# Expert stages of a transformer-like chain: shared tiles first, whole-tile weight residuals on GpSimd, the residual x added by TensorE

## The chip, the cores and the metric

One Trainium2 chip, all 8 cores. Each core runs the whole chain on one sequence of 256 tokens, with the same weights; no core talks to another. The metric is device time in microseconds (us) of the slowest core.

## The reference

x of a core is [256, 256] (tokens, features). Eight layers follow each other, each `x = x + layer(layernorm(x))`:

```
x = x + attention_alibi(LN(x))      # 16 heads                       stage a0
x = x + experts0(LN(x))             # 16 experts, top 4, gated       stage f01
x = x + retention(LN(x))            #                                stage rt
x = x + experts0(LN(x))             #                                stage f03
x = x + attention_slots(LN(x))      # 16 heads                       stage a1
x = x + experts1(LN(x))             # 8 experts, top 2               stage f15
x = x + selective_scan(LN(x))       #                                stage ss
x = x + experts1(LN(x))             #                                stage f17
```

The expert layers are

```
probs = softmax(h @ router.T);  share = the top k of probs (in experts0 divided by their sum), else 0
routed = sum over e of share[:, e] * ((silu(h @ gate_e) * (h @ up_e)) @ down_e)      # width 176 each
shared = (silu(h @ sh_gate) * (h @ sh_up)) @ sh_down                                 # width 704, or 352
experts0 = routed + sigmoid(h @ sh_gate_w) * shared;      experts1 = routed + shared
```

Everything is float32. The kernel gets it from reduced-precision products: each operand is split into a high part (type fp32r) and the rest, the residual, and three products are added (high·high, high·low, low·high).

## The kernel before

The code is written by hand: each stage is a block in which every engine runs its own list, ordered by semaphores; all engines meet at a barrier between stages. PSUM has eight banks of 2 KB for a partition.

**An expert stage** is `ffn_block`. All experts are laid side by side, so the hidden width is 16 × 176 + 704 = 3520 in experts0 and 8 × 176 + 352 = 1760 in experts1, cut into T = 28 and 14 tiles of 128 hidden features; the shared expert stands last. A tile's weights come in one DMA of 384 KB into a ring of 6 (`w`, in `ffn_inputs`): 512 columns of gate and up, 256 of down. For tile t:

- ScalarE casts the 512 gate and up columns to `gu_h` (`high_gate_up`, L683); GpSimd makes their residual `gu_l` (`low_gate_up`, helper L170). VectorE makes both parts of the 256 down columns (`split_down`, L760 and L762).
- TensorE multiplies them with x: `gate_up(t)`, 12 products of 128x256 into one of five banks `gu` (the fifth is `route`, which first serves the router). `AHEAD` = 4 tiles ahead of the down products.
- ScalarE takes silu (L689), VectorE multiplies by up (`activate`, L744). TensorE spreads the token's share of the tile's expert over the partitions by a product with a one-hot matrix (`broadcast`, L634), VectorE multiplies (`weigh`, L753): `hidden`. ScalarE casts it (L695), VectorE takes its residual (`low_hidden`, L767).
- TensorE adds six down products into the bank `out` (`project`).

**The router** runs at the stage's head: transposes of xn (L177), logits (L653), then on VectorE some twenty small operations on 128x32 numbers (L775 to L807): softmax, top k, and a split of the shares into three bf16 parts, `parts`. TensorE transposes these (L661). The gate of the shared expert is one more share, so every tile is weighed and needs the whole chain first.

The list of each engine sets the order. On ScalarE, round t of the loop is

```python
            for t in range(T):
                if t + BANKS < T:
                    high_gate_up(t + BANKS)
                if t + 1 < T:
                    high_hidden(t + 1)
                if t + AHEAD < T:
                    silu(t + AHEAD)
```

and on VectorE `weigh(t + 2)`, `low_hidden(t + 1)`, `split_down`, `activate(t + 4)`. GpSimd runs its residuals in order of t. SyncE loads tile t once both residuals of tile t − 6 are made.

**Ends.** Every stage ends with `dve_finish`: x += out (L152), statistics (L138, L141), variance (L143); GpSimd takes its power −0.5 (L158) and VectorE writes `xn` (L146). Meanwhile TensorE runs products that nothing reads (`pe_stay_busy`, L185), as it does at the head of several stages. The last stage adds x in halves (L834) and stores. In rt the last part is a gated pair of layers: gate products into three banks (L1002), down products (L1008) into rt_D; its inner sum `hh` is added to x on VectorE. In ss the last part is an output product into `b_rows` (L1908).

## Time and profile before

| | |
|---|---|
| median of 3 runs (range) | 783.34 us (782.69 to 786.13) |
| the profiled execution's own time | 771.75 us |
| its span, slowest core (all cores 760.7 to 769.8) | 769.8 us |
| TensorE busy (weight loads) | 691.7 us, 90% (591.1, 77%) |
| VectorE busy | 609.3 us, 79% |
| ScalarE busy | 450.5 us, 59% |
| GpSimd busy | 384.6 us, 50% |
| read from HBM | 79.20 MB, 103 GB/s over the span |

All rows below are of that core. PE is TensorE's multiplication, PEld its loading of weights, DVE is VectorE, ACT ScalarE, POOL GpSimd, SP SyncE. A row of the timeline gives start, duration, engine, line, operation, output<-inputs, shape and count, and in brackets how long the engine had been idle before it and what ended that. A DVE or POOL row's duration includes the time in which it has been issued and doesn't get through. An fp32 product shows as two records, one of fp32r as one. Names of buffers lack their stage's number (`f_gu` is any of the banks of any expert stage).

### The profile page before, as it was taken

To read this page: it belongs to the slowest core of one execution; us is meant where nothing else is said; L and a number is where in the kernel's file an instruction comes from. 1 tells how busy PE (TensorE), PEld (TensorE's weight loads), DVE (VectorE), ACT (ScalarE), POOL (GpSimd) and SP (SyncE) were. 2 spreads that over 40 slices of the span, in tenths; PEclk is the share of its full clock that TensorE was granted. 3 is DMA by queue.
4 is the path that set the end of the run, shared out by engine and by line. 5 is a ranking of instruction groups with operands and counts; after the bars stand their busy time and mean duration, and the time that the engine had idled before them with its cause. 6 is when DMAs were issued, how large, how long until landed. Compare 5 with 4: busy or idle time off the path is not lost. (4 is left out here: it accounts for less than half of the span.)

```text
span 769.8 us, 13383 instructions; the slowest of 8 cores (760.7 to 769.8 us)
## 1 busy us (share of the span) xinstructions
PE 691.7 (90%) x4466; PEld 591.1 (77%) x4466; DVE 609.3 (79%) x1194; ACT 450.5 (59%) x1125; POOL 384.6 (50%) x310
## 2 busy tenths in 40 slices
PE   4999989997989899879999998888489999999887
PEld 3888859995757799669999995875377887878687
DVE  3777669994724899767878785985799999999597
ACT  3655335552114455455666644437899999999253
POOL 2544134443113344355666634420388998989442
PEclk9899999999999899998999999999699999999999
DMA  7653015576200455701322500455433333432041
GB/s 207 170 145 112 2 42 145 164 198 202 85 1 12 126 169 150 241 1 35 104 70 89 184 14 0 146 149 152 113 87 106 97 106 100 104 103 69 1 140 39
DMA packets 31013, 80.45 MB, mean 105 GB/s; under 512 B 4465, under 2 KB 5873, under 8 KB 30594
## 3 DMA queue, kind: packets, MB, share of 16 engines
q1 hardware_dynamic: 30946, 79.60, 35.9%
q8 instruction: 37, 0.61, 0.3%
q14 instruction: 30, 0.25, 0.1%
HBM read 79.20 MB, written 0.39 MB: 103 GB/s over the span
## 5 line engine op out<-in xcount | busy, mean ns | idle before, releaser
L2017 POOL TENSOR_TENSOR ss_hc<-ss_state,ss_crow 128x1024 f32<-128x1024 f32 x64 | 149.0, 2356 | 46.7 <-DVE ss_state L2108 46.7
L170 POOL TENSOR_TENSOR f_gu_l<-ffn_inputs,f_gu_h 128x512 fp32r<-128x512 f32 x84 | 96.0, 1148 | 104.6 <-ACT f_gu_h L683 104.5
L2108 DVE TENSOR_TENSOR_SCAN ss_state<-ss_decay,ss_dbu 128x1024 f32<-128x1024 f32 x64 | 141.8, 2268 | 0.2
L1888 PE MATMUL ss_y<-ss_hc,ident 128*128 128x256 f32 x512 | 119.4, 384 | 6.8 <-DVE ss_rest L2047 5.8
L1888 PEld LDWEIGHTS ss_y<-ss_hc,ident 128*128 128x128 f32 x512 | 95.1, 192 | 19.2 <-issue 6.2
L1974 ACT ACTIVATE ss_decay<-ss_dt,ss_a_neg 128x256 f32<-128x256 f32 x256 | 106.2, 493 | 0.0
L163 PE MATMUL f_gu<-f_x_h,f_gu_h 128*128 128x256 f32 x280 | 79.9, 286 | 0.0
L164 PE MATMUL f_gu<-f_x_l,f_gu_h 128*128 128x256 f32 x280 | 79.3, 283 | 0.0
L165 PE MATMUL f_gu<-f_x_h,f_gu_l 128*128 128x256 f32 x280 | 79.1, 282 | 0.0
L170 POOL TENSOR_TENSOR a_w_l<-attn_inputs,a_w_h 128x512 fp32r<-128x512 f32 (+1 forms) x32 | 63.4, 1983 | 23.0 <-ACT a_w_h L1469 17.7
L683 ACT ACTIVATE f_gu_h<-ffn_inputs 128x512 fp32r<-128x512 f32 x84 | 51.4, 630 | 38.9 <-PEq L1750 15.1
L767 DVE TENSOR_TENSOR f_hidden_l<-f_hidden,f_hidden_h 128x256 fp32r<-128x256 f32 x84 | 68.4, 814 | 0.6
L1990 ACT ACTIVATE ss_scaled_u<-ss_uT,ss_bT 128x256 f32<-128x256 f32 x160 | 67.6, 493 | 0.0
L695 ACT ACTIVATE f_hidden_h<-f_hidden 128x256 fp32r<-128x256 f32 x84 | 35.1, 418 | 42.6 <-DVE f_hidden L753 42.2
L163 PE MATMUL f_out<-f_down_h,f_hidden_h 128*128 128x256 f32 x168 | 53.4, 318 | 6.7 <-DVE f_hidden_l L767 4.1
L689 ACT ACTIVATE f_act_g<-f_gu 128x256 f32<-128x256 f32 x70 | 26.7, 384 | 49.0 <-PE f_gu L165 48.6
L163 PEld LDWEIGHTS f_gu<-f_x_h,f_gu_h 128*128 128x128 f32 x280 | 53.8, 192 | 0.2
L164 PEld LDWEIGHTS f_gu<-f_x_l,f_gu_h 128*128 128x128 f32 x280 | 53.9, 192 | 0.0
L165 PEld LDWEIGHTS f_gu<-f_x_h,f_gu_l 128*128 128x128 f32 x280 | 53.8, 192 | 0.0
L1865 PE MATMUL ss_dbu<-ident,ss_scaled_u 128*128 128x128 f32 x320 | 42.8, 278 | 9.9 <-DVE ss_state L2108 9.5
L1865 PEld LDWEIGHTS ss_dbu<-ident,ss_scaled_u 128*128 128x128 f32 x320 | 36.1, 142 | 17.6 <-issue 11.1
L164 PE MATMUL f_out<-f_down_l,f_hidden_h 128*128 128x256 f32 x168 | 47.6, 283 | 0.0
(384 smaller groups left out, 1849.3 us busy)
## 6 DMA issues: line engine op xcount, KB each, us to landing
ffn_inputs<-in_f_w SPq DMA_DIRECT2D x84, 384.0 KB, 3.9
ss_crow<-ss_c_rows SPq DMA_DIRECT2D x64, 256.0 KB, 3.3
attn_inputs<-in_a_w SPq DMA_DIRECT2D x16, 640.0 KB, 4.2
attn_inputs<-in_a_w SPq DMA_DIRECT2D x16, 512.0 KB, 5.0
ffn_inputs<-in_f_hot SPq DMA_DIRECT2D x2, 896.0 KB, 11.4
attn_inputs<-in_rt_wqkvg SPq DMA_DIRECT2D x1, 1024.0 KB
attn_inputs<-in_rt_decay SPq DMA_DIRECT2D x1, 1024.0 KB, 11.9
ffn_inputs<-in_f_hot SPq DMA_DIRECT2D x2, 448.0 KB, 10.3
```

Source lines behind the costliest of these rows:

```text
L163: nc.tensor.matmul(bank, highs[0], highs[1], start=start, stop=False, **kw)
L164: nc.tensor.matmul(bank, highs[0], lows[1], start=False, stop=False, **kw)
L165: return nc.tensor.matmul(bank, lows[0], highs[1], start=False, stop=stop, **kw)
L170: return nc.gpsimd.tensor_tensor(low, value, high.bitcast(F32), ALU.subtract)
L683: nc.scalar.activation(gu_h[:, t % BANKS, :], w[:, t % RING, 0:GU], ACT.Copy).then_inc(gu_high, 1)
L767: nc.vector.tensor_tensor(hidden_l[:, t % HIDDEN, :], hidden[:, t % HIDDEN, :], hidden_h[:, t % HIDDEN, :].bitcast(F32), ALU.subtract).the ...
L1865: last = nc.tensor.transpose(dbu[k % SLOTS][:, i, kc, half * P:(half + 1) * P], scaled_u[:, turns(k) % 2, i, half, kc * P:(kc + 1) * P], s ...
L1888: last = nc.tensor.matmul(y[:, m, :], sh.ident[:, :], hc[:, k % DEEP, i, m, :], start=k == 0 and i == 0 and m == 0, stop=k == PAIRS - 1 an ...
L1974: last = nc.scalar.activation(decay[:, k % DEEP, i, m, :], dt[:, m, :], ACT.Exp, scale=a_neg[:, m, 2 * k + i:2 * k + i + 1])
L1990: last = nc.scalar.activation(scaled_u[:, turns(k) % 2, i, half, :], uT[:, half, :], ACT.Copy, scale=bT[:, half, 2 * k + i:2 * k + i + 1])
L2017: nc.gpsimd.tensor_tensor(hc[:, i, 0:n, :, :], state[:, i, 0:n, :, :], crow[:, k % CROWS, 0:n, :].rearrange("p (i a) t -> p i a t", a=1).b ...
L2108: nc.vector.tensor_tensor_scan(state[:, i, :, :, :].rearrange("p i k t -> p (i k t)"), decay[:, i, :, :, :].rearrange("p i k t -> p (i k t)"),
```

## The change

1. **Order of tiles.** The shared expert's tiles come first (`shared` = 6 of 28, 3 of 14); they are not weighed, so `broadcast` and `weigh` remain for 22 and 11 tiles. Its gate no longer goes through the shares: after the shared tiles VectorE does x += gate · out (L861), and the routed tiles start a new sum. The shares are transposed after `project(SHARED − 2)`, and TensorE waits for them a tile later.
2. **Splits of weights.** ScalarE casts all 768 columns of a tile, GpSimd makes the residual of all 768; `split_down` is gone. Seven slots for the parts.
3. **Order of casts** on ScalarE: in a round first hidden, then weights (tile t + 6), then silu. At the head a tiny Exp, then the first tile's cast; casts of the other tiles lie between those of the router and the silus. VectorE copies one half of xT, the residual of x is taken in halves.
4. **Banks.** Four gate-up banks, two banks for `out` (one per half of the tokens), router in the broadcast banks.
5. **Residual x.** In a0, a1, ss, f15 and f17 TensorE adds x (identity times x) into the output bank as its first product; in rt it adds x and hh, before the down products. Statistics are read from PSUM (in f01 and f03 from x, after an add per half), and ScalarE copies the sum to x after the variance. The fillers at the head of a0, a1 and the expert stages are gone or replaced by this product.

```diff
-def dve_finish(nc, sh, dve, chain, out, var_ready, rstd_ready):
-    chain.link(nc.vector.tensor_tensor(sh.x[:, :, :], sh.x[:, :, :], out, ALU.add))
-    dve_layer_norm(nc, sh, dve, chain, var_ready, rstd_ready)
+def pe_residual(nc, sh, out):
+    nc.tensor.matmul(out, sh.ident[:, :], sh.x[:, :, :], start=True, stop=False, skip_group_check=True)
+
+def act_finish(nc, sh, act, out, var_ready, x_taken):
+    act.wait_ge(var_ready, 1)
+    nc.scalar.activation(sh.x[:, :, :], out, ACT.Copy).then_inc(x_taken, 1)
...
-    BANKS, RING = 5, FFN_RING
-    DOWN = AHEAD + 1
+    BANKS, RING, SPLITS = 4, FFN_RING, 7
...
             for t in range(RING, T):
-                sp.wait_ge(down_low, t - RING + 1)
-                sp.wait_ge(gu_low, t - RING + 1)
+                sp.wait_ge(w_low, t - RING + 1)
...
             for t in range(AHEAD):
                 gate_up(t)
-            pe.wait_ge(parts_ready, 1)
-            for j in range(CT):
-                last = nc.tensor.transpose(turned[:, j * P:(j + 1) * P], parts[:, j, :], sh.identb[:, :])
-            last.then_inc(shares_banked, 1)
-            pe.wait_ge(shares_ready, 1)
...
             for t in range(T):
-                if t and t + AHEAD < T:
+                if t + AHEAD < T:
                     gate_up(t + AHEAD)
-                if t + 3 < T:
+                if t == SHARED - 1:
+                    pe.wait_ge(shares_ready, 1)
+                    pe.wait_ge(*loads.onehot_in)
+                    broadcast(SHARED)
+                    broadcast(SHARED + 1)
+                if t == SHARED:
+                    broadcast(SHARED + 2)
+                if t >= SHARED and t + 3 < T:
                     broadcast(t + 3)
                 project(t)
+                if t == SHARED - 2:
+                    pe.wait_ge(parts_ready, 1)
...
-                nc.scalar.activation(gu_h[:, t % BANKS, :], w[:, t % RING, 0:GU], ACT.Copy).then_inc(gu_high, 1)
+                nc.scalar.activation(w_h[:, t % SPLITS, :], w[:, t % RING, :], ACT.Copy).then_inc(w_high, 1)
...
+            nc.scalar.activation(warm[:, :], sh.minus_half[:, 0:1], ACT.Exp)
+            high(0)
...
             for t in range(T):
-                if t + BANKS < T:
-                    high_gate_up(t + BANKS)
-                if t + 1 < T:
+                if t and t + 1 < T:
                     high_hidden(t + 1)
+                if t + 6 < T:
+                    high(t + 6)
                 if t + AHEAD < T:
                     silu(t + AHEAD)
...
+                if gated and t == SHARED - 1:
+                    dve.wait_ge(down_done, SHARED)
+                    for j in range(CT):
+                        nc.vector.scalar_tensor_tensor(out=sh.x[:, j, :], in0=out[j][:, :], scalar=gate[:, j:j + 1],
+                                                       in1=sh.x[:, j, :], op0=ALU.mult, op1=ALU.add).then_inc(shared_added, 1)
...
+            for j in range(CT):
+                nc.tensor.matmul(E[:, j, 0:D], sh.ident[:, :], sh.x[:, j, :], start=True, stop=False, skip_group_check=True)
+                nc.tensor.matmul(E[:, j, 0:D], sh.ident[:, :], hh[:, j, :], start=False, stop=False, skip_group_check=True)
```

ScalarE in f01, a few rounds of the loop (`gu_h` or `w_h`: cast of weights; `hidden_h`: cast of hidden; `act_g`: silu). Before:

```order
L683 ACTIVATE f01_gu_h<-ffn_inputs 128x512
L695 ACTIVATE f01_hidden_h<-f01_hidden 128x256
L689 ACTIVATE f01_act_g<-f01_gu0 128x256
L683 ACTIVATE f01_gu_h<-ffn_inputs 128x512
L695 ACTIVATE f01_hidden_h<-f01_hidden 128x256
L689 ACTIVATE f01_act_g<-f01_gu1 128x256
```

With the change:

```order
L717 ACTIVATE f01_hidden_h<-f01_hidden 128x256
L705 ACTIVATE f01_w_h<-ffn_inputs 128x768
L711 ACTIVATE f01_act_g<-f01_gu0 128x256
L717 ACTIVATE f01_hidden_h<-f01_hidden 128x256
L705 ACTIVATE f01_w_h<-ffn_inputs 128x768
L711 ACTIVATE f01_act_g<-f01_gu1 128x256
```

The cast of hidden now stands directly behind the silu and ahead of the cast of weights, which has half as many columns again.

VectorE in an expert stage, from the splits of the shares to the first residuals of hidden. Before:

```order
L804 CAST f_parts<-f_share 128x2x17
L805 TENSOR_TENSOR f_left<-f_share,f_parts 128x34
L806 CAST f_parts<-f_left 128x2x17
L807 TENSOR_TENSOR f_parts<-f_left,f_parts 128x2x17
L744 TENSOR_TENSOR f_act_g<-f_act_g,f_gu 128x256
L811 COPY f_shares<-f_route 128x256
L744 TENSOR_TENSOR f_act_g<-f_act_g,f_gu 128x256
L753 TENSOR_TENSOR f_hidden<-f_act_g,f_bcast 128x256
```

With the change:

```order
L823 TENSOR_TENSOR f_share<-f_share,f_inv 128x32
L783 TENSOR_TENSOR f_hidden<-f_act_g,f_gu 128x256
L798 TENSOR_TENSOR f_hidden_l<-f_hidden,f_hidden_h 128x256
L783 TENSOR_TENSOR f_hidden<-f_act_g,f_gu 128x256
L826 CAST f_parts<-f_share 128x2x16
L827 TENSOR_TENSOR f_left<-f_share,f_parts 128x32
L828 CAST f_parts<-f_left 128x2x16
L829 TENSOR_TENSOR f_parts<-f_left,f_parts 128x2x16
L783 TENSOR_TENSOR f_hidden<-f_act_g,f_gu 128x256
L798 TENSOR_TENSOR f_hidden_l<-f_hidden,f_hidden_h 128x256
```

Hidden of the shared tiles now comes straight from the activation, and the router's operations lie between those of the first tiles.

TensorE at the end of rt (gate products, down products). Before:

```order
L1002 MATMUL rt_A<-rt_featT,attn_inputs 128x256 x4
L1002 MATMUL rt_B<-rt_featT,attn_inputs 128x256 x4
L1002 MATMUL rt_C<-rt_featT,attn_inputs 128x256 x4
L1008 MATMUL rt_D<-attn_inputs,rt_act_g 128x256 x6
L185 MATMUL rt_A<-xT,ident 128x512 x4
```

With the change:

```order
L1056 MATMUL rt_C<-rt_featT,attn_inputs 128x256 x4
L1060 MATMUL rt_D<-x,ident 128x256
L1061 MATMUL rt_D<-rt_hh,ident 128x256
L1060 MATMUL rt_D<-x,ident 128x256
L1061 MATMUL rt_D<-rt_hh,ident 128x256
L1065 MATMUL rt_D<-attn_inputs,rt_act_g 128x256 x6
```

Four products stand between the gate products and the down products.

## Rows read from the trace of the kernel before

**Rows 1.** Busy time by stretch, the stages f01 and f03.
```profile
core 2: us, PE busy (x) PEld busy (x) DVE busy (x) ACT busy (x) POOL busy (x), PEclk, DMA share, GB/s
102.90:183.60 80.70, 74.57 (x554) 68.01 (x554) 73.03 (x177) 39.80 (x90) 32.13 (x31) 0.98 0.56 158
243.20:323.20 80.00, 74.09 (x554) 68.35 (x554) 71.95 (x177) 40.71 (x91) 33.89 (x31) 0.96 0.56 167
```

**Rows 2.** Busy time by stretch, parts of f01 and f03.
```profile
112.00:120.00 8.00, 5.65 (x38) 5.23 (x38) 6.47 (x23) 2.58 (x7) 2.33 (x2) 0.79 0.12 44
120.00:175.00 55.00, 53.83 (x422) 50.83 (x421) 54.17 (x117) 28.97 (x66) 22.98 (x21) 1.00 0.68 186
...
252.00:260.00 8.00, 5.35 (x26) 4.87 (x27) 6.06 (x26) 2.87 (x7) 2.00 (x2) 0.61 0.12 45
```

**Rows 3.** Timeline of the middle of f01.
```profile
127.98 0.28 PE L634 MATMUL f_bcast<-f_shares,ffn_inputs 128*128 128x256 bf16 x1
...
152.59 0.28 PE L634 MATMUL f_bcast<-f_shares,ffn_inputs 128*128 128x256 bf16 x1
...
153.52 0.41 DVE L753 TENSOR_TENSOR f_hidden<-f_act_g,f_bcast 128x256 f32<-128x256 f32 x1
...
153.77 1.10 POOL L170 TENSOR_TENSOR f_gu_l<-ffn_inputs,f_gu_h 128x512 fp32r<-128x512 f32 x1 [1.45 <-ACT f_gu_h L683]
...
153.85 1.30 DVE L767 TENSOR_TENSOR f_hidden_l<-f_hidden,f_hidden_h 128x256 fp32r<-128x256 f32 x1
...
154.97 0.28 PE L634 MATMUL f_bcast<-f_shares,ffn_inputs 128*128 128x256 bf16 x1
...
169.76 0.28 PE L634 MATMUL f_bcast<-f_shares,ffn_inputs 128*128 128x256 bf16 x1
```

**Rows 4.** Two VectorE lines: shortest, median, longest in ns; first and last start.
```profile
L767 DVE TENSOR_TENSOR f_hidden_l<-f_hidden,f_hidden_h x84: 414/977/1323, 116.5 to 764.9; 128x256 fp32r<-128x256 f32 x84
...
L753 DVE TENSOR_TENSOR f_hidden<-f_act_g,f_bcast x84: 410/414/422, 115.2 to 764.0; 128x256 f32<-128x256 f32 x84
```

**Rows 5.** Timeline of the head of f01.
```profile
103.61 1.09 POOL L170 TENSOR_TENSOR f_gu_l<-ffn_inputs,f_gu_h 128x512 fp32r<-128x512 f32 x1 [0.35 <-ACT f_gu_h L683]
...
105.22 4.66 POOL L170 TENSOR_TENSOR f_gu_l<-ffn_inputs,f_gu_h 128x512 fp32r<-128x512 f32 x4 [0.52 <-ACT f_gu_h L683]
105.59 0.36 PE L163 MATMUL f_gu<-f_x_h,f_gu_h 128*128 128x256 f32 x1
...
107.75 1.18 DVE L760 CAST f_down_h<-ffn_inputs 128x256 fp32r<-128x256 f32 x1
...
113.96 0.13 PEld L661 LDWEIGHTS f_route<-identb,f_parts 128*128 128x128 bf16 x2 [2.58 <-DVE f_parts L807]
```

**Rows 6.** Timeline of the head of f03.
```profile
245.89 0.36 PE L163 MATMUL f_gu<-f_x_h,f_gu_h 128*128 128x256 f32 x1
...
247.02 1.28 ACT L705 ACT_TABLE_LOAD   x1
```

**Rows 7.** Forms of 1024 columns in a1: GpSimd's first residual, ScalarE's casts (sum, mean ns).
```profile
324.40 2.35 POOL L170 TENSOR_TENSOR a_w_l<-attn_inputs,a_w_h 128x1024 fp32r<-128x1024 f32 x1 [0.55 <-ACT a_w_h L1469]
...
L1469 ACT ACTIVATE a_w_h<-attn_inputs 128x1024 fp32r<-128x1024 f32 x16 | 16.8, 1053 | 5.6 <-PEq L578 5.6
```

**Rows 8.** Timeline, the final adds of f01, f03 and f17.
```profile
179.87 0.69 DVE L152 TENSOR_TENSOR x<-x,f_out 128x512 f32<-128x512 f32 x1 [1.33 <-PE f_out L165]
...
319.45 0.69 DVE L152 TENSOR_TENSOR x<-x,f_out 128x512 f32<-128x512 f32 x1 [1.33 <-PE f_out L165]
...
766.67 0.75 DVE L834 TENSOR_TENSOR x<-x,f_out 128x256 f32<-128x256 f32 x2 [1.32 <-PE f_out L165]
```

**Rows 9.** Timeline of PE, the ends of rt and ss.
```profile
233.83 1.89 PE L1002 MATMUL rt_C<-rt_featT,attn_inputs 128*128 128x256 f32 x8
235.56 2.75 PE L1008 MATMUL rt_D<-attn_inputs,rt_act_g 128*128 128x256 f32 x12
...
720.99 2.00 PE L1908 MATMUL ss_b_rows<-attn_inputs,ss_yT 128*128 128x256 f32 x8 [0.97 <-DVE ss_yT L2135]
```

**Rows 10.** Timeline of PE, the first gate-up of f17.
```profile
729.52 0.36 PE L163 MATMUL f_gu<-f_x_h,f_gu_h 128*128 128x256 f32 x1
```

353 lines of the change are left out of this document (198 added, 155 removed).

## The prediction

> **What bounds the kernel now.** I read the stretches by stage first. The program is nine stages in line, so a stage's gain is the program's. The gated expert stages f01 and f03 (28 tiles) take 80.7 and 80.0 us, and in each TensorE and VectorE are both busy nine tenths of the time [rows 1]. The ungated f15 and f17 have 14 tiles; the columns for them read alike. The finer stretches show that an expert stage has two parts: a middle where both engines are full and the granted clock is 1.00, and a hole some 9 us after its start, where PE is busy 5.65 of 8 us at a mean granted clock of 0.79 in f01, and 5.35 us at 0.61 in f03 [rows 2].
>
> The timeline gives the middle its period. From the broadcast product at 127.98 to the one at 169.76 us lie 17 tiles: 2.46 us each. Where nothing waits (152.59 to 154.97) PE needs 2.38 us: 12 gate and up products at 0.12 (1.44), the rest broadcast and down products (0.94) [rows 3]. So PE loses 0.08 us a tile, to VectorE, and the same rows show how: GpSimd starts its residual at 153.77 and takes 1.10 us, VectorE's residual of hidden starts at 153.85 and takes 1.30 [rows 3]. That operation takes 414 ns when it is free, 977 in the median, 1323 at worst, while the one that reads a PSUM bank (hidden from act_g and bcast) always takes 410 to 422 [rows 4]. A VectorE operation with both inputs in SBUF waits until GpSimd's has ended.
>
> The hole is the router. Its shares are ready only after some 20 small dependent VectorE operations, and those stand behind two splits of down weights, each operation of which took 1.2 us while GpSimd ran (1.18 in the row). PE's weight loads sat idle 2.58 us before the transposes of the shares at 113.96 [rows 5]. In the hole the clock falls: a mean of 0.79 between the levels 1 (2.4 GHz) and a half (1.2) is 3.4 of the 8 us at the lower, one of 0.61 is 6.2 us [rows 2].
>
> **The change, part by part.** The execution shown took 771.75 us with a span of 769.8; the median of the runs is 783.34. I sum against 771.75 and move the median by the same amount.
>
> *Steady tile.* VectorE loses both operations of the split of down weights. Left are two with a PSUM input, 0.33 us from start to start (153.52 to 153.85 [rows 3]), and the residual of hidden. ScalarE's cast grows from 512 to 768 columns: 1.053 us at 1024 bounds it from above and three quarters of that, 0.79, from below; I take 0.84. GpSimd grows likewise: 1.09 at 512 and 2.35 at 1024 give 1.72 half way [rows 5, 7]; half as much again as 1.09 is 1.64, the lower end. Both fit in a tile of 2.38: ScalarE is busy 28.97 of 55 us in the middle [rows 2], 1.3 a tile, and gets 0.25 more. What decides is the phase. ScalarE now does the cast of hidden before the weight cast of the same round, not after it, so VectorE's residual is released 0.8 us before GpSimd's next operation can start. Count from the end of a gate-up: silu to 0.45, cast of hidden to 0.8, weight cast (it waits for the down products at 0.94) to 1.85, GpSimd 1.95 to 3.67, that is, to 1.29 after the next gate-up's end. VectorE's residual is ready at 1.2: it waits 0.1 us. So PE bounds: 2.38 a tile, and 2.19 for a tile of the shared expert, which has no broadcast. DMAs are issued when GpSimd has done a tile; nothing is late there (384 KB per 2.38 us is 165 GB/s, the middle now moves 186 [rows 2]).
>
> *A gated stage, from first gate-up to final add.* Now 105.59 to 179.87, 74.3 us [rows 5, 8]. With the change the products alone are 22 × 2.38 + 6 × 2.19 = 65.5. At the start PE waits for GpSimd: six residuals back to back, one per 1.75 us, against 1.44 of gate-up: 1.2 us lost until the first down product. Handing over from shared to routed tiles (shares copied, two broadcasts, then the gated sum of the shared expert on VectorE between two down products, two operations of 0.41, under a gate-up of 1.44): 0.5. And one term that I call the **small-op waits**: GpSimd is now busy without a break from 104 to 114 us, just where the router's chain runs. Rows of now tell the price: four GpSimd operations took 4.66 us and each VectorE operation beside them 1.18 [rows 5], one per GpSimd operation. In the chain the probabilities, the two share products, and the four splits of the shares have both inputs in SBUF or are copies there, and the first activations and the first residual of hidden stand behind them in VectorE's queue. Walking it through for f01: probabilities at 107.6, first activation 112, second 115.6, first residual of hidden 116.0, so the first down product starts at 116.1 and not 114.2, the second at 119.4, and the seventh round is 3.0 us late. Bounds: 0 (every small operation slips between two of GpSimd's) to 6 (twice that). I take 3.0. Sum 65.5 + 1.2 + 0.5 + 3.0 = 70.2, from 105.8 (first residual 0.63 longer, first cast behind a tiny Exp) to 176.0, add at 176.2: f01 **3.6 us shorter**. By the Trainium skill (SBUF — State Buffer, Who interferes with whom) the pair of ports is an exclusive lock held for a whole instruction, and a tensor_scalar in SBUF may take it too. By that rule two more operations of a gated chain would wait, an estimated 2 us more, and f01 would gain 1.6; no row shows a small one beside GpSimd.
>
> f03 is alike, but ScalarE comes from Silu. The Exp table load of 1.28 us at 247.02 [rows 6] moves to the head of the stage, ahead of the first cast and of xT, where PE waits for both. It was hidden, now it is paid: start 1.28 + 0.18 later than 245.89 [rows 6], and against 319.45 [rows 8] the stage gains 319.45 − (247.35 + 70.2 + 0.2): **1.7**. f01, f15 and f17 start with Exp loaded (they show no such load now), so there the tiny Exp costs 0.2.
>
> *Ungated stages*, 14 tiles with 3 shared: 11 × 2.38 + 3 × 2.19 = 32.7, + 1.2 + 0.5. Here the walk is less kind: the four splits of the shares fall among running GpSimd operations and hold back the second residual of hidden by up to 3.4 us; I take 2.4. Sum 36.8 from 729.7 to 766.5, add 766.7, against 729.52 and 766.67 now [rows 8, 10] (f15 alike): **0** each, bounds +2.4 and −2 (3.4 of wait and 1 of a clock that fell).
>
> *Ends of stages.* In a0, a1 and ss the add of x (0.69 us [rows 8], 0.72 with its link) leaves the path: 3 × 0.72 = **2.2**. ScalarE's copy of the sum back to x, 512 columns, an estimated 0.6 from the 1.053 of 1024 [rows 7], runs beside GpSimd's rstd, which xn waits for anyway; if that cover is gone it costs up to 0.6 a stage. The residual product replaces a filler in a0 and a1; in ss it is new, two fp32 products' worth at 256 columns or 0.87 us by the rt rows, and PE is idle 0.97 there [rows 9]: free, with 0.1 to spare. In rt four products of 128x256 are new ahead of the down products. Eight records of that kind take 1.73 (233.83 to 235.56) and four products are eight records, PE has no gap there [rows 9]: **−1.73 + 0.72 = −1.0**. Expert stages: with two banks the first half is taken 0.36 us early: 0.3 in f01 and f03, 1.05 in f15 (add gone as well), 0.4 in f17: **2.05**. bn_stats now reads PSUM. A row with a PSUM input and one without take 414 ns both [rows 4], so I add nothing. The Trainium skill (VectorE: DVE Perf Modes, on the trn2 errata) counts 62 cycles more for a PSUM source than for an SBUF source, some 65 ns; for nine in line that would be 0.6 us less gained.
>
> *Sum*: 3.6 + 1.7 + 0 + 0 + 2.2 − 1.0 + 2.05 = 8.5 gained: 763.3 for this execution, **774.9** for the median.
>
> **Rivals.** A, *the pauses vanish*: small-op waits nil in all four stages. Gains 6.6, 4.7, 2.4, 2.4 and 3.2 at the ends: 19.3, so 764.0. For: the chain is not needed until the fifth shared tile, and small operations are 0.17 us long. Against: activations are queued behind them.
> B, *the lock decides each tile*, the slower side: if GpSimd's residual of 1.72 starts just before VectorE's each time, VectorE needs 0.33 + 0.33 + 1.72 + 0.34 = 2.72 a tile and becomes the bound; 0.34 more than 2.38 on 22 + 22 + 10 tiles and 10 in f17 is 21.8: 796.7. For: this is what rows 3 show today. Against: the order of casts is turned. It decides once the weight cast ends before the hidden cast's residual has started.
> C, *the small-op waits are twice as long* (6 in the gated stages) and PE's pauses bring the lower clock (ungated −2 each, their bound): 0.6 − 1.3 − 4 + 3.2 = −1.5: 784.8. For: the 1.2 us rows of the splits, one per GpSimd operation. Against: GpSimd itself falls idle when ScalarE waits for an activation, and lets them through. The Trainium skill's rule on tensor_scalar (above) would lead here.
> D, *the adds do not leave the path*: ScalarE's copy waits for the variance and is later than rstd, or statistics from PSUM are slow. Then 2.9 of the ends is lost: 777.8. Against: rows 4 show no price of a PSUM input.
>
> **How the numbers follow.** Forecast 0.52, A 0.20, C 0.15, B 0.07, D 0.06. A measurement of this kernel can tell 0.5% (3.9 us) from no change: faster is below 779.4, slower above 787.3. Of the forecast's own case 0.05 lies above 779.4 (bounds of the waits), of D 0.01, and of C 0.04 lies above 787.3. Faster 0.47 + 0.20 + 0.05 = 0.72; same 0.05 + 0.01 + 0.11 = 0.17; slower 0.07 + 0.04 = 0.11. The range leaves out the better half of A, all of B and the tail of C, 0.2 together: 764.0 to 785.0.
>
> **What would show it.** Right: period between broadcasts near 2.38; residual of hidden near 0.42 to 0.6 us; no idle time of PE before the transposes of shares; GpSimd's 768-column row 1.6 to 1.75; VectorE's small operations in the first 12 us up to 1.7 us long; f03 starting its gate-ups 1.4 us later; rt about 1 us longer. Wrong: a period above 2.5, a GpSimd row over 2.0, or granted clock below 0.9 in the first 20 us of a stage.

## The result and the profile after

The changed kernel takes 763.99 us (median of 4 runs, 763.19 to 765.38). Against comparable runs of the kernel before the ratio is 0.989, 95% interval 0.985 to 0.994: 8.2 us of the 771.75 of the profiled execution, where the forecast's sum was 8.5. For that execution the forecast was 763.3, 0.7 from the median measured. Moved onto the median of 783.34 it was 774.9, 10.9 above, and the median measured stands at the lower end of the range of 764.0 to 785.0: the forecast took over the 12 us by which the runs behind 783.34 were longer than the profiled one, and they did not come again. TensorE's clock differs between executions, of the kernel before too (in some, pairs of cores are granted 0.81 through rt and f03 and are 14 us longer), so single spans and stages are compared below on cores with a mean clock of 0.965 or more, where the span is 767 us before and 759.2 with the change.

The stages tell that the sum was right and its terms were not. A stage lasts from GpSimd's `rstd` to the next, and is the median of eight cores:

| us | a0 | f01 | rt | f03 | a1 | f15 | ss | f17 |
|---|---|---|---|---|---|---|---|---|
| before | 96.2 | 79.3 | 57.9 | 80.5 | 151.1 | 43.6 | 208.0 | 44.6 |
| after | 95.8 | 72.9 | 59.5 | 75.5 | 152.7 | 44.0 | 206.9 | 45.8 |
| gained | 0.4 | 6.5 | −1.6 | 5.1 | −1.6 | −0.4 | 1.1 | −1.2 |
| forecast | 0.7 | 3.9 | −1.0 | 2.0 | 0.7 | 1.05 | 0.7 | 0.4 |

(The forecast's ends of the expert stages are added to those stages.)

**The middle.** First the stretches of f01's middle and of a piece of f17; columns as in [rows 1].

```profile
120.00:168.00 48.00, 47.91 (x401) 46.83 (x401) 26.07 (x67) 30.45 (x62) 31.40 (x20) 1.00 0.72 209
```
```profile
728.00:744.00 16.00, 13.27 (x86) 12.58 (x85) 10.82 (x20) 6.72 (x14) 8.52 (x6) 0.79 0.42 124
```

In the middle PE has no pause and VectorE is busy 54% of the time, where both had been busy 98% of it [rows 2]. The timeline there, one engine after the other (rows of other operations left out), gives the period:

```profile
141.43 0.28 PE L647 MATMUL f_bcast<-f_shares,ffn_inputs 128*128 128x256 bf16 x1
...
143.71 0.28 PE L647 MATMUL f_bcast<-f_shares,ffn_inputs 128*128 128x256 bf16 x1
...
142.71 0.42 DVE L798 TENSOR_TENSOR f_hidden_l<-f_hidden,f_hidden_h 128x256 fp32r<-128x256 f32 x1
...
141.18 1.55 POOL L178 TENSOR_TENSOR f_w_l<-ffn_inputs,f_w_h 128x768 fp32r<-128x768 f32 x1 [0.73 <-ACT f_w_h L705]
```

2.28 us between two broadcasts (2.27 or 2.28 for 16 periods on end), and the residual of hidden starts as GpSimd's ends (142.73) and takes 0.42: it no longer waits, and GpSimd's 768 columns take 1.55. The 2.38 of [rows 3] held 0.11 us of pause. In the trace of before, the broadcast of 152.59 and the first down product at 152.75 have 0.16 between them, since that product waited for this row, which ends at 152.61:

```profile
151.46 1.15 DVE L767 TENSOR_TENSOR f_hidden_l<-f_hidden,f_hidden_h 128x256 fp32r<-128x256 f32 x1
```

With the change the down product starts 0.04 behind the broadcast (141.47).

The forecast was read on core 2 of the kernel before, and its 2.46 is not the only period of that kernel. On core 2 and core 7 f01's periods alternate between about 2.37 and 2.55. On five cores two of 2.28 are followed by one of 2.64, 2.40 in the mean. On core 5 all are 2.28, and f01 takes 76.3 us there. One tile of VectorE on core 5, before the change:

```profile
140.02 0.41 DVE L753 TENSOR_TENSOR f_hidden<-f_act_g,f_bcast 128x256 f32<-128x256 f32 x1
140.35 1.03 DVE L767 TENSOR_TENSOR f_hidden_l<-f_hidden,f_hidden_h 128x256 fp32r<-128x256 f32 x1
141.31 0.28 DVE L760 CAST f_down_h<-ffn_inputs 128x256 fp32r<-128x256 f32 x1
141.62 0.42 DVE L762 TENSOR_TENSOR f_down_l<-ffn_inputs,f_down_h 128x256 fp32r<-128x256 f32 x1
141.97 0.41 DVE L744 TENSOR_TENSOR f_act_g<-f_act_g,f_route 128x256 f32<-128x256 f32 x1
```

From start to start these are 0.33 + 0.96 + 0.31 + 0.35 + 0.33 = 2.28 us without a gap. VectorE was full, wait included, at just PE's 2.27. Where the residual waits 1.27 in the median (core 2), or the cast of down weights waits too (1.19 for 0.28 in every third tile of core 0), VectorE's queue is longer than PE's work, and PE pays the rest.

**The head of f17.** VectorE from its first residual of hidden, and what PE does:

```profile
726.84 1.69 DVE L798 TENSOR_TENSOR f_hidden_l<-f_hidden,f_hidden_h 128x256 fp32r<-128x256 f32 x1
728.45 0.41 DVE L783 TENSOR_TENSOR f_hidden<-f_act_g,f_gu 128x256 f32<-128x256 f32 x1
728.78 1.49 DVE L826 CAST f_parts<-f_share 128x16 bf16<-128x16 f32 x1
730.30 1.78 DVE L827 TENSOR_TENSOR f_left<-f_share,f_parts 128x16 f32<-128x16 f32 x1
732.12 1.72 DVE L828 CAST f_parts<-f_left 128x16 bf16<-128x16 f32 x1
733.87 0.18 DVE L829 TENSOR_TENSOR f_parts<-f_left,f_parts 128x16 bf16<-128x16 f32 x1
733.97 0.41 DVE L786 TENSOR_TENSOR f_act_g<-f_act_g,f_gu 128x256 f32<-128x256 f32 x1
734.30 0.42 DVE L798 TENSOR_TENSOR f_hidden_l<-f_hidden,f_hidden_h 128x256 fp32r<-128x256 f32 x1
```
```profile
734.77 0.58 PE L171 MATMUL f_out<-f_w_h,f_hidden_h 128*128 128x256 f32 x1 [2.62 <-DVE f_hidden_l L798]
735.15 0.41 PE L172 MATMUL f_out<-f_w_l,f_hidden_h 128*128 128x256 f32 x1
```

Operations on 16 numbers take 1.49, 1.78 and 1.72 us; the fourth, when GpSimd has stopped, 0.18. Behind them stands the second residual of hidden, for which PE waits 2.62 us, and then PE goes on at the lower level of 1.2 GHz (0.21 us from product to product for 0.12) until 741: a mean of 0.79 over 728 to 744. The pause is 2.62 to 2.64 us on all eight cores, in f15 as in f17. The lower clock came behind it on four of the eight in f17 and on seven in f15, for 3.4 or 6.8 us. On core 0 it did not come in f17 (PE's product behind the pause, and the stretch 728 to 744 there):

```profile
729.48 0.39 PE L171 MATMUL f_out<-f_w_h,f_hidden_h 128*128 128x256 f32 x1 [2.63 <-DVE f_hidden_l L798]
...
728.00:744.00 16.00, 14.11 (x116) 13.63 (x117) 12.97 (x26) 8.39 (x17) 10.44 (x7) 1.00 0.17 50
```

On cores at the full clock f15 takes 42.9 us and f17 45.1.

In f01 the splits fell into a gap of GpSimd and took 0.17 to 0.19; what waited there were others, two of them with one input:

```profile
108.90 0.95 DVE L811 TENSOR_SCALAR f_total<-f_total 128x2 f32<-128x2 f32 x1
...
110.08 1.27 DVE L813 TENSOR_SCALAR f_gate<-f_exps 128x2 f32<-128x2 f32 x1
...
112.93 1.47 DVE L823 TENSOR_TENSOR f_share<-f_share,f_inv 128x32 f32<-128x32 f32 x1
```

PE's pauses before the first two down products of f01 are 0.67 and 0.61 us, however: the loop has room for most of it.

**a1**, which the forecast had only with its end, lost 1.6 us. Laid side by side, the two traces are alike to 0.3 us up to the tenth head. There VectorE and GpSimd in the trace of before, and then after:

```profile
406.42 0.68 DVE L1598 TENSOR_TENSOR a_qk<-a_cosed,a_swapped 128x512 f32<-128x512 f32 x1
...
406.58 2.75 POOL L170 TENSOR_TENSOR a_w_l<-attn_inputs,a_w_h 128x1024 fp32r<-128x1024 f32 x1 [1.25 <-ACT a_w_h L1469]
```
```profile
395.15 2.84 DVE L1656 TENSOR_TENSOR a_qk<-a_cosed,a_swapped 128x512 f32<-128x512 f32 x1
...
395.08 2.36 POOL L178 TENSOR_TENSOR a_w_l<-attn_inputs,a_w_h 128x1024 fp32r<-128x1024 f32 x1 [1.25 <-ACT a_w_h L1526]
```

Before, VectorE was 0.16 us ahead of GpSimd, and GpSimd waited (2.75 for 2.36). After, it is 0.07 behind, and waits itself: 2.84 for 0.68. Everything later in the stage is 1.9 us late. (Three rotations at the head of the stage wait in both kernels, 2.77 and 2.56 us the first two.)

**rt and f03.** In rt the four products are where the forecast put them, at its price (228.94 to 230.67, 1.73 us). In f03 the table load is the first thing ScalarE does:

```profile
238.20 1.28 ACT L719 ACT_TABLE_LOAD   x1 [2.86 <-PEq L132]
239.50 0.20 ACT L719 ACTIVATE f_warm<-minus_half 128x1 f32<-128x1 f32 x1
```

### The profile page after: what moved, and what is told of

It is laid out like the page before. It is cut to its first block and busy times, and to the rows that moved or that the text cites. A ratio compares the mean times of both kernels' runs of the same rounds, so it can differ in the third digit from the quotient of the medians.

```text
span 763.0 us, 12982 instructions; the slowest of 8 cores (755.6 to 763.0 us)
## 1 busy us (share of the span) xinstructions
PE 688.2 (90%) x4458; PEld 593.5 (78%) x4458; DVE 537.8 (70%) x1016; ACT 467.5 (61%) x1131; POOL 428.2 (56%) x306
## 5 line engine op out<-in xcount | busy, mean ns | idle before, releaser
L178 POOL TENSOR_TENSOR f_w_l<-ffn_inputs,f_w_h 128x768 fp32r<-128x768 f32 x84 | 140.1, 1686 | 52.1 <-ACT f_w_h L705 52.0
L171 PE MATMUL f_gu<-f_x_h,f_w_h 128*128 128x256 f32 x336 | 99.1, 295 | 3.0 <-POOL f_w_l L178 2.1
L172 PE MATMUL f_gu<-f_x_l,f_w_h 128*128 128x256 f32 x336 | 96.7, 288 | 0.0
L173 PE MATMUL f_gu<-f_x_h,f_w_l 128*128 128x256 f32 x336 | 96.5, 287 | 0.0
L705 ACT ACTIVATE f_w_h<-ffn_inputs 128x768 fp32r<-128x768 f32 x84 | 70.0, 845 | 9.1 <-PE f_out L173 8.4
L171 PEld LDWEIGHTS f_gu<-f_x_h,f_w_h 128*128 128x128 f32 x336 | 66.1, 197 | 5.4 <-POOL f_w_l L178 3.0
L172 PEld LDWEIGHTS f_gu<-f_x_l,f_w_h 128*128 128x128 f32 x336 | 66.3, 197 | 0.0
L173 PEld LDWEIGHTS f_gu<-f_x_h,f_w_l 128*128 128x128 f32 x336 | 66.1, 197 | 0.0
L786 DVE TENSOR_TENSOR f_act_g<-f_act_g,f_gu 128x256 f32<-128x256 f32 x66 | 27.6, 419 | 51.7 <-ACT f_act_g L711 51.7
L171 PE MATMUL f_out<-f_w_h,f_hidden_h 128*128 128x256 f32 x168 | 54.3, 323 | 6.8 <-DVE f_hidden_l L798 6.8
L711 ACT ACTIVATE f_act_g<-f_gu 128x256 f32<-128x256 f32 x84 | 32.0, 381 | 42.7 <-PE f_gu L173 42.4
L1924 PE MATMUL ss_dbu<-ident,ss_scaled_u 128*128 128x128 f32 x320 | 42.9, 278 | 9.5 <-DVE ss_state L2170 9.1
```

The lines of the kernel that those rows point to most:

```text
L171: nc.tensor.matmul(bank, highs[0], highs[1], start=start, stop=False, **kw)
L172: nc.tensor.matmul(bank, highs[0], lows[1], start=False, stop=False, **kw)
L173: return nc.tensor.matmul(bank, lows[0], highs[1], start=False, stop=stop, **kw)
L178: return nc.gpsimd.tensor_tensor(low, value, high.bitcast(F32), ALU.subtract)
L705: nc.scalar.activation(w_h[:, t % SPLITS, :], w[:, t % RING, :], ACT.Copy).then_inc(w_high, 1)
L1924: last = nc.tensor.transpose(dbu[k % SLOTS][:, i, kc, half * P:(half + 1) * P], scaled_u[:, turns(k) % 2, i, half, kc * P:(kc + 1) * P], s ...
```

## The experiments

All are edits of the changed kernel. Theory L: the path that VectorE and GpSimd share is held for a whole GpSimd instruction, and every VectorE operation that needs it (two inputs in SBUF, or a copy or tensor_scalar there) waits out what is left of it, however small it is.

### The router's small results in PSUM

```diff
+        small = lambda i, n: bcast[1][:, S + 64 * i:S + 64 * i + CT * n].rearrange("p (j r) -> p j r", j=CT)
+        exps, share, left = small(0, R), small(1, E), small(2, E)
+        total = bcast[1][:, S + 192:S + 192 + CT]
```

> The changed kernel with the router's small results (exps, total, share, left) held in free columns of a PSUM bank, so that all but one of VectorE's small operations of the router have an input in PSUM; nothing else is changed. Theory L (the shared path between VectorE and GpSimd is held for a whole GpSimd instruction, and an operation with a PSUM input does not need it): the four splits of the shares in f15 and f17 fall from 1.49, 1.78 and 1.72 us to 0.2 each, PE's 2.6 us of idle time before the second down product and the lower clock behind it (5 us or so) go, the two tensor_scalar operations of f01 and f03 (0.95 and 1.27 us) fall to 0.2. f15 and f17 each 4 to 5 us shorter, f01 and f03 0.5 to 1 each: 9 to 12 us less than the changed kernel's 764.0, so about 753. Rival S (small operations are slow at the head of a stage because GpSimd and VectorE both load the SBUF or because semaphores are slow there, not because of a lock): rows stay within 0.3 us of what they are, time within 1 us of 764.0.

Ratio 0.980 (0.977 to 0.983) to the kernel before; core span 749.6 (six cores), 9.6 less than the changed kernel. f15 40.0 (4.0 less), f17 42.2 (3.6 less), f01 72.0 (0.8 less); f03 was granted 0.79 to 0.90 on all cores here and is not compared. At the full clock f15 and f17 are 2.9 us shorter each (42.9 to 40.0, 45.1 to 42.2), which is the price of the waits alone; the other 1.1 and 0.7 are the clock that no longer falls. In f17 the same four splits, in the timeline of VectorE (core 2):

```profile
734.79 0.16 DVE L828 CAST f_parts<-f_bcast 128x16 bf16<-128x16 f32 x1
734.99 0.18 DVE L829 TENSOR_TENSOR f_bcast<-f_bcast,f_parts 128x16 f32<-128x16 f32 x1
735.21 0.17 DVE L830 CAST f_parts<-f_bcast 128x16 bf16<-128x16 f32 x1
735.41 0.17 DVE L831 TENSOR_TENSOR f_parts<-f_bcast,f_parts 128x16 bf16<-128x16 f32 x1
```

and the stretch that answers to 728 to 744 above (the stage starts 6 us later in the span here):

```profile
734.00:750.00 16.00, 15.47 (x128) 14.84 (x127) 13.49 (x27) 9.90 (x20) 13.88 (x8) 1.00 0.41 120
```

Theory L holds and rival S falls: GpSimd is busier there than in the changed kernel (13.9 of 16 us for 8.5), and the small operations take 0.17 beside it. PE's pause and the low clock are gone. Both tensor_scalar went to 0.16 to 0.17. That is the rule of the Trainium skill (SBUF — State Buffer, Who interferes with whom): one owner of the pair of ports for a whole instruction, copies, casts and tensor_scalar among those that can take it, and no conflict for an operation with one SBUF input outside those modes. The two tensor_scalar waited 0.8 and 1.1 us, as the forecast had priced them by that rule and left out of the sum. But the stage did not lose these 2 us: with all small waits gone f01 is 0.8 us shorter.

### GpSimd's residual in two instructions

```diff
-                pool_low(nc, w[:, t % RING, :], w_h[:, slot, :], w_l[:, slot, :]).then_inc(w_low, 1)
+                for c in (slice(0, 384), slice(384, 768)):
+                    last = pool_low(nc, w[:, t % RING, c], w_h[:, slot, c], w_l[:, slot, c])
+                last.then_inc(w_low, 1)
```

> The changed kernel with every residual of the experts' weights on GpSimd cut in two instructions of 384 columns each instead of one of 768. Theory L (held for a whole instruction): the longest waits halve; no residual of hidden over 1.2 us (now 1.69), the splits of shares 0.2 to 1.0 us, PE's idle time before the second down product in f15 and f17 2.6 to under 1 us; the period stays 2.27. GpSimd's pair takes 1.55 to 1.65 us. Total 4 to 8 us less than 764.0. Rival: if VectorE doesn't get in between two GpSimd instructions that follow one another, waits stay at 1.7 us or more and the time stays within 1 us.

Ratio 0.982 (0.980 to 0.985), core span 753.4, 5.8 less than the changed kernel; f15 41.1, f17 43.3. The split and the instruction that it waits for:

```profile
L829 DVE TENSOR_TENSOR f_left<-f_share,f_parts x4: 191/866/932, 114.2 to 740.3; 128x32 f32<-128x32 f32 x2, 128x16 f32<-128x16 f32 x2
```
```profile
L178 POOL TENSOR_TENSOR f_w_l<-ffn_inputs,f_w_h x168: 861/870/1232, 104.9 to 761.0; 128x384 fp32r<-128x384 f32 x168
```

(minimum, median and maximum in ns.) The longest wait is one instruction of 384 columns, as it was one of 768. So VectorE does get in between two GpSimd instructions that follow each other. A pair takes 1.74, not the 1.55 to 1.65 expected.

### The order of VectorE's queue

```diff
             activate(2)
+            activate(3)
+            low_hidden(1)
             split_share()
-            activate(3)
...
-                if t + 1 < T:
+                if t and t + 1 < T:
                     low_hidden(t + 1)
```

> The changed kernel with VectorE's second residual of hidden and fourth activation ahead of the four splits of the shares, nothing else changed. Theory L: the splits still wait for GpSimd's instructions one by one and PE's transposes stand right behind the second down product, so the idle time moves from that product to the transposes: f15 and f17 change by 0 to -1 us each, f01 and f03 by less than 0.5, total 762 to 764. Rival Q (the order of VectorE's queue is the whole price, the shares are not needed so early): PE's idle time of 2.6 us and the clock's fall vanish, 4 to 5 us less in each of f15 and f17, total 754 to 756.

f15 41.8 and f17 44.0, 2.2 and 1.8 less than the changed kernel, f01 1.2 more; core span 757.8, 1.4 less. `f_left` still takes 1.49 to 1.74 us, and the longest wait of PE is now for it: 1.6 us before the transposes. Neither expectation was met whole. A microsecond of the pause of 2.6 went, and the rest of it moved to the transposes as theory L has it; rival Q, that the queue's order is the whole price, is out. Behind the pause of 1.6 the clock stayed at the full level on all eight cores, in f15 and in f17, so at the full clock the gain is 1.1 us each.

### ScalarE's old order of casts

```diff
+                if t + 6 < T:
+                    high(t + 6)
                 if t and t + 1 < T:
                     high_hidden(t + 1)
-                if t + 6 < T:
-                    high(t + 6)
```

> The changed kernel with ScalarE's casts in the middle of a stage in the old order (the weight cast before the cast of hidden). Rival B of the prediction (the lock decides each tile then): the residual of hidden waits behind GpSimd's every time, at 1.3 to 2.0 us instead of 0.42, the period goes from 2.27 to about 2.7, 54 tiles more by 0.4 each: about 786. Theory M (GpSimd is busy only 1.52 of 2.27 us, VectorE has 1 us of slack per tile, so the residual's wait fits in): the rows of the residual grow to 1.0 to 1.9 us but the period stays at 2.27 to 2.35 and the time grows by 0 to 4 us: 764 to 768.

```profile
L798 DVE TENSOR_TENSOR f_hidden_l<-f_hidden,f_hidden_h x84: 412/1566/1720, 121.1 to 773.7; 128x256 fp32r<-128x256 f32 x84
```

(Shortest, median and longest in ns.) The residual of hidden now waits in nearly every tile, as rival B said, and it costs nothing: period 2.27 or 2.28, f01 72.5, core span 757.0. Rival B's price rested on 2.72 us of VectorE a tile; 0.33 + 0.33 + 1.57 is 2.23 and stays just below PE's 2.27. The order of casts, which the forecast made the deciding argument, does not decide the period once VectorE makes no residual of weights. The old order is even the better one: f01 is 0.4 us shorter with it, and at the full clock f15 42.2 for 42.9 and f17 44.4 for 45.1, since the one long period behind the handover (2.93 us in f17, 2.65 in f01) is 2.27 to 2.31. In f15 the clock behind the pause fell on one core of eight here and on seven with the change; that is the rest of the 1.8 us between the medians, and why it did is open.

### The residual of the down weights back on VectorE

```diff
+                sp.wait_ge(down_low, t - RING + 1)
                 sp.wait_ge(w_low, t - RING + 1)
...
-                pool_low(nc, w[:, t % RING, :], w_h[:, slot, :], w_l[:, slot, :]).then_inc(w_low, 1)
+                pool_low(nc, w[:, t % RING, 0:GU], w_h[:, slot, 0:GU], w_l[:, slot, 0:GU]).then_inc(w_low, 1)
...
+                nc.vector.tensor_tensor(w_l[:, slot, GU:GU + D], w[:, t % RING, GU:GU + D], w_h[:, slot, GU:GU + D].bitcast(F32),
+                                        ALU.subtract).then_inc(down_low, 1)
```

> The changed kernel with the residual of the down weights (128x256 a tile) back on VectorE and GpSimd's residual back at 512 columns; order of casts, order of tiles and banks as changed. Theory M (VectorE's second operation with both inputs in SBUF is what cost the old middle its 0.19 us a tile): the period returns from 2.27 to 2.40 to 2.50, f01 and f03 each 3 to 5 us longer, f15 and f17 1 to 3. Rival (the period was set by something else that the change moved, as the banks or the ring of six): it stays within 0.03 of 2.27 and the stages within 1 us.

f01 75.5 and f03 77.7, 2.7 and 2.2 longer, but f15 and f17 2.1 and 1.6 shorter. Neither expectation was met whole. The period stays 2.27, as the rival had it, and f01 and f03 grow by almost what theory M said, for another cause. On every core PE pauses before the gate-up of the seventh tile, the first whose ring slot has to be loaded anew: 1.3 to 2.3 us in f01, 1.7 to 2.3 in f15 and f17. Most cores have single longer periods behind it (on core 2 of f01 3.69, 2.80 and 2.90). What ScalarE waited for in f01 (core 0), and what the queue that issues the loads waited for, here and in the changed kernel:

```profile
ACT f_w_h L707 <- DMA ffn_inputs<-in_f_w: 18.5, 17, 3.6
...
SPq L622 <- DVE f_w_l L806: 47.8, 22, 8.0
...
SPq L621 <- POOL f_w_l L178: 40.5, 22, 4.3
```

(Sum in us, times, longest.) ScalarE waits for loads, 17 times; in the changed kernel's f01 there is no such row. A ring slot is free only when VectorE's residual is made too, and that is later, so the next load starts later: the longest wait for a free slot is 8.0 us for 4.3. The same wait is why f15 and f17 got shorter. In f17 (core 0) ScalarE, GpSimd and the third of the four splits:

```profile
731.72 0.84 ACT L707 ACTIVATE f_w_h<-ffn_inputs 128x768 fp32r<-128x768 f32 x1 [3.97 <-DMA ffn_inputs<-in_f_w]
...
732.64 1.26 POOL L178 TENSOR_TENSOR f_w_l<-ffn_inputs,f_w_h 128x512 fp32r<-128x512 f32 x1 [4.91 <-ACT f_w_h L707]
...
729.01 0.17 DVE L836 CAST f_parts<-f_left 128x16 bf16<-128x16 f32 x1
```

GpSimd is idle for 4.91 us for want of a load, the splits fall into that gap and take 0.16 to 0.18, and a pause of 2.0 us for the load stands where the one of 2.6 stood.

### Both parts of the middle undone

```diff
+                nc.vector.tensor_copy(w_h[:, slot, GU:GU + D], w[:, t % RING, GU:GU + D]).then_inc(down_high, 1)
...
-                nc.scalar.activation(w_h[:, t % SPLITS, :], w[:, t % RING, :], ACT.Copy).then_inc(w_high, 1)
+                nc.scalar.activation(w_h[:, t % SPLITS, 0:GU], w[:, t % RING, 0:GU], ACT.Copy).then_inc(w_high, 1)
```

> Both parts of the change that touch the middle of a stage undone together: VectorE casts the down weights and makes their residual again (GpSimd's residual and ScalarE's cast at 512 columns), and ScalarE's casts stand in the old order. Each alone left the period at 2.27. Theory V (the old period was the sum of VectorE's queue: 0.33 + 0.33 + residual of hidden with its wait 1.2 + cast 0.3 + residual of down weights 0.33, some 2.5, so one has to undo the wait and the work together): the residual of hidden at 1.0 to 1.3 in the median and the period back at 2.40 to 2.50, f01 and f03 at 77 to 80. Rival (the period came from the banks of PSUM or the order of tiles): the period stays at 2.27, as it did in each alone, and f01 stays near 75.

Ratio 1.034 (1.025 to 1.044), core span 803; f01 91.8, f03 93.5. Far over what theory V expects: the periods differ from tile to tile, from 2.3 to 3.8 us on core 0. The residual of hidden takes 1.11 in the median, as V had it. Again loads (ACT row from the waits in f01's middle, core 1):

```profile
ACT f_w_h L707 <- DMA ffn_inputs<-in_f_w: 30.8, 17, 3.1
...
PE f_out L171 <- DVE f_hidden_l L800: 6.7, 12, 0.9
```

The load of a tile waits for VectorE, ScalarE's cast waits for the load, and the cast of hidden stands behind it: a ring of waits that the two runs before do not have. The old middle (2.28 to 2.46 by core) was not rebuilt, so the new order of tiles and the banks were not ruled out as parts of it; that the old middle was VectorE's full queue rests on the row of core 5 above, where its five operations add up to the period. Shown is this: with the residual of down weights on GpSimd the period is 2.27 in either order of casts, and with it on VectorE it is 2.27 in the new order, as long as ScalarE makes the cast. Which of the two, order or cast, makes the step from there to this run, no run tells apart.

### Ends, rt, a1 and the tiny Exp

The ends of a0, a1 and ss in the old form:

```diff
-            pe_residual(nc, sh, out[:, :, :])
+            pe_stay_busy(nc, sh, zb[:, :, :], sh.xn, 1)
...
-            dve_layer_norm(nc, sh, dve, chain, out[:, :, :], var_ready, rstd_ready, (x_taken, 1))
+            dve_finish(nc, sh, dve, chain, out[:, :, :], var_ready, rstd_ready)
```

> The changed kernel with only the ends of a0, a1 and ss in the old form (filler instead of the residual product, VectorE adds x and takes its statistics from x). The prediction's term: 0.72 us a stage, so a0, a1 and ss each 0.7 longer, 2.2 in all. Rival D (ScalarE's copy or statistics from PSUM eat the gain): 0 to 0.3 a stage. What the two traces gave by stage: a0 0.4, ss 1.0 shorter with the change, a1 1.6 longer; so I expect a0 +0.4 to +0.7, ss +0.7 to +1.0. If a1's 1.6 came from its new end it would go here, to 151; if it came from one rotation (128x512, both inputs in SBUF) that stands behind a GpSimd residual for 2.84 us, a1 stays at 153 or goes by 2 either way.

a0 96.6, a1 154.0, ss 207.9: 0.8, 1.3 and 1.0 longer (a0 differs by 3 us between cores, so its 0.8 is rough). The term of 0.72 a stage holds, and is rather too small; rival D is out. a1 did not go back to 151, so its loss is not its new end.

In rt the residual products stand ahead of the second norm; in a1 GpSimd's residual is in two instructions:

```diff
             pe.wait_ge(h_ready, 1)
+            for j in range(CT):
+                nc.tensor.matmul(E[:, j, 0:D], sh.ident[:, :], sh.x[:, j, :], start=True, stop=False, skip_group_check=True)
+                nc.tensor.matmul(E[:, j, 0:D], sh.ident[:, :], hh[:, j, :], start=False, stop=False, skip_group_check=True)
             pe.wait_ge(normed, 2)
...
-            for j in range(CT):
-                nc.tensor.matmul(E[:, j, 0:D], sh.ident[:, :], sh.x[:, j, :], start=True, stop=False, skip_group_check=True)
-                nc.tensor.matmul(E[:, j, 0:D], sh.ident[:, :], hh[:, j, :], start=False, stop=False, skip_group_check=True)
...
+                for c in (slice(0, WO // 2), slice(WO // 2, WO)):
+                    last = pool_low(nc, w[:, h % RING, c], w_h[:, h % SPLIT, c], w_l[:, h % SPLIT, c])
```

> The changed kernel with two edits in two stages. In rt the four residual products (x and hh) stand ahead of the wait for the second norm, where PE is idle, instead of ahead of the down products. In a1 GpSimd's residual of 1024 columns is cut into two instructions of 512. Forecast's price of the products (1.73 us on the path): rt from 59.5 to 57.8 on a core at full clock. Rival (they were partly hidden beside the last activation): 58.5 to 59.3. Theory L for a1: the four rotations that waited (2.77, 2.57, 1.7 and 2.84 us for 0.68) wait for 512 columns at most, 1.0 to 1.7 us, and the slip of 1.9 us in the tenth head goes; a1 from 152.7 to 149 to 151. Rival: the wait is for the whole stretch of GpSimd's work, rows stay over 2.5.

Core span 754.9, 4.3 less. a1 149.0, 3.7 less and 2.1 below the kernel before, since the rotations at the head wait less too; the longest rotation is 1.74 us:

```profile
L1658 DVE TENSOR_TENSOR a_qk<-a_cosed,a_swapped x16: 680/680/1745, 318.4 to 438.9; 128x512 f32<-128x512 f32 x16
```

rt is 57.4 on the cores at the full clock against 58.45 in the changed kernel: 1.05, not 1.73, between the two expectations. PE's timeline shows the rest: the products end at 221.03 where the norm was ready at 220.2, so 0.86 us of the 1.73 covered idle time and 0.87 delays the transposes, since fillers stand ahead.

Without the tiny Exp:

```diff
-            nc.scalar.activation(warm[:, :], sh.minus_half[:, 0:1], ACT.Exp)
```

> The changed kernel without the tiny Exp at the head of the expert stages. The prediction's term: in f03 the table load of 1.28 us (and 0.18 of the Exp) is off the path to the first gate-up, which starts 1.4 us earlier; f01, f15 and f17 0.2 us shorter. Theory: the load moves ahead of the exponentials of the router, which gated stages don't need before the fifth shared tile, so f03 is 1.0 to 1.4 shorter (75.4 to about 74.2), the others 0 to 0.2. Rival: the load delays ScalarE's weight casts 3 and 4 and with them GpSimd, so that f03 gets back less than 0.5.

Core span 757.2, 2.0 less. f03 74.3, 1.15 less; f01 and f15 0.1 and 0.2 less, f17 0.4 more, within its spread over the cores (45.0 to 47.1). Part of f03's 1.15 is the clock: it is 1.00 on three cores here (74.2 us), and 0.95 to 0.98 on all in the changed kernel. The term of f03's head was right.

### All of it together

The edits on PSUM, the tiny Exp and a1 as above, and in rt

```diff
-            pe_stay_busy(nc, sh, E[:, 0, :], sh.xT, 3)
+            for j in range(CT):
+                nc.tensor.matmul(E[:, j, 0:D], sh.ident[:, :], sh.x[:, j, :], start=True, stop=False, skip_group_check=True)
             pe.wait_ge(h_ready, 1)
+            for j in range(CT):
+                nc.tensor.matmul(E[:, j, 0:D], sh.ident[:, :], hh[:, j, :], start=False, stop=False, skip_group_check=True)
+            pe_stay_busy(nc, sh, A[:, 0, :], sh.xT, 1)
             pe.wait_ge(normed, 2)
```

> Four edits on the changed kernel, each in stages of its own: the router's small results in PSUM (all four expert stages), no tiny Exp (f03 above all), a1's GpSimd residual in two instructions of 512 columns, and in rt the residual products of x right behind the output products in place of fillers and those of hh as soon as hh is there, with one filler behind them. From the stage times of the single runs: f01 71.9, rt 57.7 (59.5 less 1.73), f03 73.4, a1 148.9, f15 40.0, f17 42.2, a0 and ss as changed; 16 us less than the changed kernel, about 748 us, 0.97 of before. Rival: with PE waiting less, its clock falls more often or the stages' gains overlap, so that less than 12 us are seen.

Ratio 0.972 (0.968 to 0.977) to the kernel before, median 764.31 us beside 781.67 of the changed kernel and 786.25 of the one before, on this chip. Core span 742.6 (six cores): 16.6 less than the changed kernel, about what the parts sum to (9.6 + 4.3 + 2.0). f15 39.9, f17 42.4, a1 149.0; rt and f03 ran at 0.76 to 0.90 in the trace and are not compared. Then with a1's residual in four instructions,

```diff
-                for c in (slice(0, WO // 2), slice(WO // 2, WO)):
+                for c in (slice(i * WO // 4, (i + 1) * WO // 4) for i in range(4)):
```

> The same, with a1's GpSimd residual in four instructions of 256 columns. Theory L: the rotations (128x512) wait 0.7 us at most instead of 1.3, so a1 is another 0.5 to 1.5 us shorter than in the kernel with two. Rival: four instructions cost GpSimd 0.3 to 0.5 us more a head and its residual becomes late for PE: a1 longer than 149.

Ratio 0.971 (0.967 to 0.974), core span 741.9, a1 148.1, longest rotation 1.22 us: 0.9 better in a1, as theory L has it. The whole times of these last two do not tell them apart; both beat the changed kernel and the one before.

And the changed kernel itself, with no edit:

> The changed kernel once more, on the chip of these runs, to compare with: 0.989 of before (0.985 to 0.994), the stage times as in its first trace to 0.5 us (f01 72.9, f03 75.4, f15 44.0, f17 45.8 as the median of cores, a1 152.7 with one rotation of 2.84 us in the tenth head). If the 2.84 us row were a chance of one execution, it would be absent here and a1 at 151.

Ratio 0.994 (0.991 to 0.997), less of a gain than the 0.989 expected, while its core span at a mean clock of 0.965 or more is 759.1 again, for 767.6 of the kernel before: on this chip most cores run at a mean of 0.94 and gain less. f01 72.9, f15 43.9, f17 46.3, a1 153.0. The tenth head's rotation takes 2.85 us on six cores, as on all eight in the first trace, and 0.68 on the two whose clock was low (0.87) in a1. In the kernel with VectorE's residual of down weights the tie fell the other way: all rotations from the fourth on take 0.68, and a1 lasts 150.4 to 152.1.

## Why the prediction was right, and where it was not

- **Bound and mechanism** of the middle: right. VectorE's residual of hidden waited for GpSimd, and with less work VectorE no longer holds PE up. But the reason given for its not waiting (the order of casts) was not needed: it may wait in every tile.
- **Steady tile 2.38**: too long. It was read where nothing seemed to wait, and held a pause of 0.11 us; the products need 18 × 0.12 + 0.11 = 2.27. On 22 tiles that is 2.4 us in each gated stage, the largest error in f01 and f03; 2.16 for 2.19 on the shared tiles adds 0.2. GpSimd's 768 columns, put at 1.72 with 1.64 as the lower end, take 1.55.
- **Small-op waits, gated, 3.0 us**: twice too large. With start and handover the forecast had 4.7 us of pauses in f01's loop; measured are 3.2 (first gate-up at 106.92, first half's add at 172.63, last product some 0.36 later, so 66.1 us, less 22 × 2.27 + 6 × 2.16). With the tile that makes 4.1, less 0.4 for the start (below): on core 2, where the forecast was read, f01 went from 80.8 to 72.9, 7.9 us for 3.9. In the table the error is 2.6, since core 2 had been 1.5 above the median of cores.
- **Start of the expert stages, 0.2 us**: too short. From `rstd` to the first gate-up it is 0.57 us more in f01, 0.36 in f15 and 0.86 in f17, and in f03 1.9 to 2.2 for 1.46.
- **Small-op waits, ungated, 2.4 us**: right in place, short in size. Undoing the waits gave 2.9 us at the full clock in each stage, and 4.0 and 3.6 in the medians, where the lower clock behind the pause came on top on seven and four of eight cores. It was named in the bounds (2.4 and a clock that falls, in rival C too) and not taken.
- **f03's table load**: right, first gate-up 1.3 us later after the transposes (242.20 less 238.24, against 106.92 less 104.23 in f01), and 1.15 back without it. One sign that the forecast had set for being wrong did show here: over the first 20 us of f03 the mean granted clock was 0.83 on six cores and 0.91 on two.
- **rt −1.0**: right, 1.0 to 1.1 on the cores at the full clock (57.4 to 58.4 or 58.5); on the others, at a mean of 0.97 before and after, it is longer, and the median moved by 1.6.
- **Ends 0.72 each**: right in kind, 0.8 to 1.3 by the experiment. In the expert stages the part behind the last down product is 0.2 us shorter in f01, 1.0 in f15 and 0.4 in f17, for 0.3, 1.05 and 0.4. Statistics from PSUM cost nothing that shows: two take 0.76 us, and 0.75 from SBUF. The Trainium skill's 62 cycles (VectorE: DVE Perf Modes, trn2 errata) do not appear in these rows.
- **a1**: not foreseen. The forecast took it that a stage whose work is unchanged keeps its time, and put at nothing what the phase of two engines there can do; 0.2 us decided between two waits of 0.4 and 2.2.
- **Rivals.** A (no waits at all) was nearer in f01 and f03, C in f15 and f17; B and D are out.

The total was near by luck: errors of +2.6 and +3.1 met −1.5, −1.6, −2.3 and −0.6.

## What to carry to other kernels

Work moved to GpSimd is paid by every VectorE operation that shares its path, by the instruction and not by the byte: look for chains of small operations beside it, and give them an operand in PSUM, or cut GpSimd's instruction. A period read from a timeline is the sum of its products only if each gap in it has been looked at, and another core may show a shorter one. And when a ring slot is freed by an engine late in its queue, the price shows up as a wait for a load somewhere else.
